# Reordering a pair of batches in a fused cross-attention and MLP block

### Which function is being tuned?

```python
xq = layer_norm(x, qn_w, qn_b)            # x: 32 x 256 x 256
ctx = layer_norm(context, cn_w, cn_b)     # context: 32 x 77 x 256
q = (xq @ q_w).reshape(B, N, H, D)        # 16 heads of 16
kv = (ctx @ kv_w).reshape(B, M, 2, H, D)
k, v = kv[:, :, 0], kv[:, :, 1]
attn = jnp.einsum('bnhd,bmhd->bhnm', q, k) * scale
attn = jnp.where(xa_mask[:, None, :, :], neg, attn)
attn = jax.nn.softmax(attn, axis=-1)
out = jnp.einsum('bhnm,bmhd->bnhd', attn, v).reshape(B, N, C)
x = x + out @ proj_w + proj_b
h = layer_norm(x, n2_w, n2_b)
h = jax.nn.gelu(h @ fc1_w + fc1_b, approximate=False) @ fc2_w + fc2_b   # 256 -> 1024 -> 256
return x + h
```

### Which lines change?

`body` of TensorE now begins with k's product and the first half of q's, right behind the last fc1 of the pair before; the second half of q's stands behind the first two scores, and steps of fc2 (or, in pair 0, warming matmuls) stand between the later scores, two more of them ahead of the last products with V than before. The context's transposes and their split stand one pair ahead, among the fc1 of the pair before, and the scale rows of x among the scores; x is scaled and split one pair ahead too, behind q's low part. For that h, the low part of q and the transposed shifts get memory of their own. q's high parts have a semaphore of their own, and the gather for the maxima waits for it alone. x is loaded at the start of a body. On GpSimd the rstd of x stands ahead of the low parts of the attention's output. Set-up ends with 13 warming matmuls where there were 8.

```diff
@@ -84,12 +84,14 @@
         xT_hi, xT_lo = sb("xT_hi", [P, KC, TN], F32R), sb("xT_lo", [P, KC, TN], F32R)
-        hT_hi, hT_lo = xT_hi, xT_lo
+        hT_hi, hT_lo = sb("hT_hi", [P, KC, TN], F32R), sb("hT_lo", [P, KC, TN], F32R)
         cT_hi, cT_lo = sb("cT_hi", [P, KC, NB * MX], F32R), sb("cT_lo", [P, KC, NB * MX], F32R)
+        oT_first = sb("oT_hi0", [P, G, N], F32R), sb("oT_lo0", [P, G, N], F32R)
         with ExitStack() as before_o:
-            q_hi, q_lo = (before_o.enter_context(nc.sbuf_tensor(n, [P, G, TN], F32R)) for n in ("q_hi", "q_lo"))
-        oT_hi = [sb(f"oT_hi{b}", [P, G, N], F32R) for b in range(NB)]
-        oT_lo = [sb(f"oT_lo{b}", [P, G, N], F32R) for b in range(NB)]
+            q_hi = before_o.enter_context(nc.sbuf_tensor("q_hi", [P, G, TN], F32R))
+        oT_second = sb("oT_hi1", [P, G, N], F32R), sb("oT_lo1", [P, G, N], F32R)
+        q_lo = sb("q_lo", [P, G, TN], F32R)
+        oT_hi, oT_lo = (oT_first[0], oT_second[0]), (oT_first[1], oT_second[1])
         k_hi, k_lo = sb("k_hi", [P, G, NB, MX], F32R), sb("k_lo", [P, G, NB, MX], F32R)
@@ -97,7 +99,7 @@
         shift = sb("shift", [P, H + 1, TT])
-        shiftT = cT_lo[0:(H + 1) * TT].rearrange("p k n -> p (k n)")[:, 0:P]
+        shiftT = sb("shiftT", [(H + 1) * TT, P], F32R)[:]
         QR = sb("QR", [RROWS, RG, TN], F32R)
@@ -187,7 +189,8 @@
         k_stored = sem("k_stored")
-        q_stored = sem("q_stored")
+        q_hi_stored = sem("q_hi_stored")
+        q_lo_stored = sem("q_lo_stored")
         v_mm = sem("v_mm")
@@ -226,7 +229,7 @@
 
-        QM_LOADS, QR_LOADS, K_STORES, Q_STORES = 6 * 16, 6 * 16, 2 * 16, 4 * 16
+        QM_LOADS, QR_LOADS, K_STORES, Q_STORES = 6 * 16, 6 * 16, 2 * 16, 2 * 16
         MASK_PARTS = 4
@@ -315,19 +318,24 @@
 
-            def store_q(j, g):
-                for part, src, done in ((0, q_hi, q_hi_done), (1, q_lo, q_lo_done)):
-                    sp.wait_ge(done, G * j + g + 1)
-                    sp.dma_start(qd[part, g * P:(g + 1) * P], src[:, g].bitcast(F32)).then_inc(q_stored, 16)
+            def store_q_high(j, g):
+                sp.wait_ge(q_hi_done, G * j + g + 1)
+                sp.dma_start(qd[0, g * P:(g + 1) * P], q_hi[:, g].bitcast(F32)).then_inc(q_hi_stored, 16)
+
+            def store_q_low(j, g):
+                sp.wait_ge(q_lo_done, G * j + g + 1)
+                sp.dma_start(qd[1, g * P:(g + 1) * P], q_lo[:, g].bitcast(F32)).then_inc(q_lo_stored, 16)
 
             def gather_q_for_maxima(j):
-                sp.wait_ge(q_stored, Q_STORES * (j + 1))
+                sp.wait_ge(q_hi_stored, Q_STORES * (j + 1))
                 sp.dma_start(QR[M:RROWS, 0:RG - 1].bitcast(F32),
...
                 sp.wait_ge(s_mm, PB * j)
+                sp.wait_ge(q_hi_stored, Q_STORES * (j + 1))
+                sp.wait_ge(q_lo_stored, Q_STORES * (j + 1))
                 for a, part in enumerate((0, 1, 0)):
@@ -354,9 +362,11 @@
             store_k(0)
-            store_q(0, 0)
-            store_q(0, 1)
+            store_q_high(0, 0)
+            store_q_low(0, 0)
+            store_q_high(0, 1)
             gather_q_for_maxima(0)
+            store_q_low(0, 1)
             gather_k_for_scores(sp, 0)
@@ -364,18 +374,19 @@
                 if ahead:
+                    load_xa(j + 2)
+                    load_xT(j + 2)
                     load_ctx(j + 2)
-                    load_xa(j + 2)
                 if prep:
                     store_k(j + 1)
-                    store_q(j + 1, 0)
+                    store_q_high(j + 1, 0)
+                    store_q_low(j + 1, 0)
                     gather_k_for_maxima(sp, j + 1)
-                    store_q(j + 1, 1)
+                    store_q_high(j + 1, 1)
                     gather_q_for_maxima(j + 1)
+                    store_q_low(j + 1, 1)
                     gather_k_for_scores(sp, j + 1)
                     gather_q_for_scores(j + 1)
-                if ahead:
-                    load_xT(j + 2)
                 if mlp:
@@ -469,10 +480,10 @@
                 add_proj_b(j, par)
+                if ahead:
+                    rstd_x(j + 2)
                 low_o(j, 0)
                 low_o(j, 1)
-                if ahead:
-                    rstd_x(j + 2)
                 rstd_h(j, 0)
@@ -517,7 +528,8 @@
                 act.wait_ge(q_mm, G * j + g + 1)
-                act.wait_ge(q_stored, Q_STORES * j)
+                act.wait_ge(q_hi_stored, Q_STORES * j)
+                act.wait_ge(q_lo_stored, Q_STORES * j)
                 act.activation(q_hi[:, g], Q[g][:], ACT.Identity, bias=bias[:, g:g + 1]).then_inc(q_hi_done, 1)
@@ -533,7 +545,8 @@
             def high_o(j, b, nxt):
-                act.wait_ge(q_stored, Q_STORES * nxt)
+                if b == 1:
+                    act.wait_ge(q_hi_stored, Q_STORES * nxt)
                 act.wait_ge(oT_done, NB * j + b + 1)
@@ -582,13 +595,12 @@
             def body(j, par, mlp, prep, ahead):
+                if prep:
+                    k_high(j + 1)
+                    q_high(j + 1, 0)
                 for p in range(PB):
                     exp(j, p)
-                    if prep and p == 3:
-                        k_high(j + 1)
-                    if prep and p == 5:
-                        q_high(j + 1, 0)
-                    if prep and p == 9:
+                    if prep and p == 1:
                         q_high(j + 1, 1)
@@ -648,7 +660,6 @@
                 dve.wait_ge(cT_mm, j + 1)
-                dve.wait_ge(shift_stored, 16 * j)
                 per_batch = cT_cols.rearrange("p k (b m) -> p (k b) m", m=MX)
@@ -658,7 +669,7 @@
                 dve.wait_ge(xs_done, KC * (j + 1))
-                dve.wait_ge(f1_mm, least(HC * (j - 1)))
+                dve.wait_ge(q_mm, G * j)
                 for k in range(KC):
@@ -817,21 +828,24 @@
             scale_x(1, SCALE_ROWS)
+            cT_split(1)
+            xT_split(1)
 
             def body(j, par, mlp, prep, ahead):
-                if prep:
-                    cT_split(j + 1)
-                    xT_split(j + 1)
                 if mlp:
                     g_low(j - 1, HC - 1)
+                if ahead:
+                    ln_stats(j + 2)
                 if prep:
...
                 if ahead:
-                    ln_stats(j + 2)
                     ln_moments(j + 2)
...
                     q_low(j + 1, 1)
+                if ahead:
+                    scale_x(j + 2, SCALE_ROWS)
+                    xT_split(j + 2)
                 o_tokens(j, 0)
@@ -873,7 +887,7 @@
                 if ahead:
-                    scale_x(j + 2, SCALE_ROWS)
+                    cT_split(j + 2)
                 for k in range(HC - 4, HC - 2):
@@ -1077,77 +1091,85 @@
             shift_transpose(0)
+            pe.wait_ge(xs_done, 2 * KC)
+            cT(1)
             pe.wait_ge(setup_done, ALL_READY)
             pe.wait_ge(shift_stored, 16)
-            keep_warm(F[0], 8)
+            keep_warm(F[0], 13)
 
...
 
-                pe.wait_ge(hT_lo_done, KC * j)
+                def fill(k):
+                    if mlp:
+                        fc2(j - 1, k // HC, k % HC)
+                    else:
+                        keep_warm(F[0], 1)
+
                 pe.wait_ge(v_done, j + 1)
                 if prep:
-                    pe.wait_ge(xs_done, KC * (j + 2))
-                    cT(j + 1)
-                    pe.wait_ge(shiftT_done, j + 1)
-                early = 3 if prep else HC - 2
-                ahead_of_scores = 0 if prep else 3
-                if mlp:
-                    for k in range(ahead_of_scores):
-                        fc2(j - 1, 0, k)
+                    k_proj(j + 1)
+                    pe.wait_ge(gelu_done, least(HC * j - 1))
+                    q_proj(j + 1, 0)
+                elif mlp:
+                    for k in range(3):
+                        fill(k)
                 scores(j, 0)
                 scores(j, 1)
-                if mlp:
-                    for k in range(ahead_of_scores, early):
-                        fc2(j - 1, 0, k)
+                if prep:
+                    pe.wait_ge(g_hi_done, least(HC * j - 2))
+                    q_proj(j + 1, 1)
+                elif mlp:
+                    for k in range(3, 6):
+                        fill(k)
                 scores(j, 2)
...
                 if prep:
-                    k_proj(j + 1)
+                    fill(0)
+                    fill(1)
                 scores(j, 4)
                 scores(j, 5)
-                if prep:
-                    pe.wait_ge(gelu_done, least(HC * j - 1))
-                    q_proj(j + 1, 0)
                 pe.wait_ge(gelu_done, HC * j)
...
                 attend(j, 1)
+                if prep:
+                    fill(2)
                 scores(j, 6)
...
                 if prep:
-                    q_proj(j + 1, 1)
+                    fill(3)
+                    fill(4)
+                if ahead:
+                    pe.wait_ge(k_lo_done, G * (j + 2))
```

(31 more changed lines are left out.)

### What did one profiled run look like?

How to read it: one execution, slowest core, us unless ns; L and a number is a source line. 1 busy time by engine, 2 the same in 40 slices (tenths; PEclk the granted TensorE clock), 3 DMA queues, 4 the chain that set the end, 5 groups by cost and what they waited for, 6 DMA issues and landing times.

```text
span 797.6 us, 16983 instructions
## 1 busy us (share of the span) xinstructions
PE 751.5 (94%) x5555; PEld 630.6 (79%) x5555; DVE 591.0 (74%) x1349; ACT 563.5 (71%) x783; POOL 181.6 (23%) x186
## 2 busy tenths in 40 slices
PE   5848899999999999999999999999999999999998
PEld 4735779788887978888797978879797888879687
DVE  4737777787787878778787878778777877868453
ACT  3617677787767777786777778677777778677832
POOL 3311214130321314031131412122141303112130
PEclk8659999999999999999999999999999999999999
DMA  8686849486685949577594948668494967749100
GB/s 263 162 113 156 120 142 138 148 142 149 145 136 158 154 126 142 139 152 142 149 151 138 134 134 156 135 155 138 146 140 149 139 147 145 132 125 132 32 27 28
DMA packets 93831, 108.87 MB, mean 136 GB/s; under 512 B 9316, under 2 KB 63832, under 8 KB 93784
## 3 DMA queue, kind: packets, MB, share of 16 engines
q1 hardware_dynamic: 93046, 107.94, 68.1%
q10 hardware_dynamic: 754, 0.53, 0.4%
HBM read 77.61 MB, written 30.83 MB: 136 GB/s over the span
## 4 chain that ended last, share of the span: by engine, by line
PE 46%; issue 22%; DMA 13%; DVE 9%; ACT 4%; POOL 3%; SPq 2%; POOLq 0%; DVEq 0%; ACTq 0%
PE A L895 12%; PE F L895 10%; PE ST L966 6%; PE A L975 5%; DMA xin<-in_x 4%; DVE shift L692 3%; DMA sd<-cT_lo 3%; DMA QM<-sd 2%; PE ST L948 2%; PE F L1020 2%; PE A L991 2%; PE F L1022 2%; PE F L1021 2%; DVE o_tok L740 2%; ACT g_hi L566 2%
## 5 line engine op out<-in xcount | busy, mean ns | idle before, releaser
L532 ACT ACTIVATE probs<-ST 78x512 f32<-78x512 f32 x256 | 137.7, 588 | 59.6 <-PE ST L966 55.5
L1020 PE MATMUL F<-w_hi,g_hi 128*128 128x256 f32 x480 | 138.5, 288 | 0.0
L1021 PE MATMUL F<-w_lo,g_hi 128*128 128x256 f32 x480 | 133.8, 279 | 0.0
L1022 PE MATMUL F<-w_hi,g_lo 128*128 128x256 f32 x480 | 133.8, 279 | 0.0
L618 DVE TENSOR_TENSOR g_lo<-g_f,g_hi 128x512 fp32r<-128x512 f32 x128 | 88.4, 690 | 40.8 <-ACT g_hi L566 38.0
L552 ACT ACTIVATE QM<-mask_u 77x2048 fp32r<-77x2048 uint8 x64 | 116.9, 1898 | 0.0
L445 POOL TENSOR_TENSOR xin<-xin,projb 128x1024 f32<-128x1024 f32 x16 | 38.2, 2388 | 313.8 <-DVE g_lo L618 299.4
L966 PE MATMUL ST<-QM,KM 127*78 127x256 f32 x512 | 94.8, 296 | 13.5 <-DMA QM<-sd 6.6
L966 PEld LDWEIGHTS ST<-QM,KM 127*78 127x78 f32 x512 | 58.7, 147 | 50.2 <-ACT probs L532 33.0
L1020 PEld LDWEIGHTS F<-w_hi,g_hi 128*128 128x128 f32 x480 | 90.3, 188 | 6.2 <-issue 6.2
L1021 PEld LDWEIGHTS F<-w_lo,g_hi 128*128 128x128 f32 x480 | 90.5, 189 | 0.0
(11 more groups left out here) (174 smaller groups left out, 1829.8 us busy)
## 6 DMA issues: line engine op xcount, KB each, us to landing
QM<-qd SPq DMA_DIRECT2D x48, 512.0 KB, 14.5
o_tok<-in_x SPq DMA_DIRECT2D x16, 512.0 KB, 4.1
xs<-in_xT SPq DMA_DIRECT2D x16, 512.0 KB, 17.9
qd<-q_hi SPq DMA_DIRECT2D x32, 256.0 KB, 2.1
qd<-q_lo SPq DMA_DIRECT2D x32, 256.0 KB, 2.0
xin<-in_x SPq DMA_DIRECT2D x16, 512.0 KB, 5.0
QR<-qd SPq DMA_DIRECT2D x16, 480.0 KB, 5.2
out<-xin SPq DMA_DIRECT2D x30, 256.0 KB, 8.9
```

The lines of the kernel that those rows point to most:

```text
L532: act.activation(probs[:, quad % NSLOT, 2 * (p % 2):2 * (p % 2) + 2], ST[p % 2][0:MX].rearrange("p (h n) -> p h n", n=N), ACT.Exp, scale=S ...
L1020: pe.matmul(dst, g_hi[:, k, tok], w2_hi[:, k], start=(k == 0), stop=False)
L1021: pe.matmul(dst, g_hi[:, k, tok], w2_lo[:, k], start=False, stop=False)
L1022: last = pe.matmul(dst, g_lo[:, k, tok], w2_hi[:, k], start=False, stop=(k == HC - 1))
```

### What were the times without the change?

| what | value |
|---|---|
| median of three runs | 801.95 us |
| the profiled execution's own time | 799.43 us |
| its span | 797.6 us |
| TensorE busy (matmul) | 751.5 us, 94% |
| TensorE busy (weight load) | 630.6 us, 79% |
| VectorE busy | 591.0 us, 74% |
| ScalarE busy | 563.5 us, 71% |
| GpSimd busy | 181.6 us, 23% |
| DMA moved | 108.87 MB, mean 136 GB/s |

### Faster or slower?

The edit cost 2.2% of the run time.

The changed kernel takes 816.99 us (median of four runs, 814.81 to 824.07) where the kernel before takes 801.25 us (median of four runs, one more than in the table above): a ratio of 1.0215, 95% interval 1.0144 to 1.0287. The forecast was 790 us, within 778 to 804. The kernel is slower, and by more than the range allowed.

The account below looks back on a forecast made before the run. The prediction took TensorE, busy 94% of the span, to bound the kernel. From 802 us it took 14 us for 14 pairs and added 2 us for warming matmuls: 790 us, 8 times in 10 within 778 to 804 us.

Parts of the forecast that it names:

- TensorE bounds the kernel, and the worth of the change is what TensorE waits: Steady state: TensorE busy 94% of the span, 45.8 us per pair; the change adds no work per pair.
- Both waits at the start of a pair: TensorE, after the context's transposes: 0.41 us for the shift rows and 0.33 us for the first exponential, both removed.
- k's and q's products fill ScalarE's table load: Start of a pair: some 2.7 us of products run while ScalarE finishes gelu and its 1.28 us table load.
- the later first exponential: ScalarE: k's and q's high parts come ahead of the first exponential, making it 1.3 us later than before.
- The 0.6 us of new waits expected at scores 3 to 5: TensorE's scores 3 to 5: about 0.6 us of new waits, the price of the later first exponential.
- 1.0 us gained per pair, 14 us in all: 0.5 us in each part of a pair, over the 14 pairs that prepare another behind them with fc2 to do.
- The first half: Up to the attention's end: fillers between later scores cover more of the exponentials, so attention ends 0.5 us earlier.
- The sum: Whole kernel: 802 - 14 + 2 = 790 us, from gains in the pairs and the cost at the head.
- The strongest way to the other side: Late x load, or VectorE's scaling and split of x, delays the output chain 1.5 us per pair; about 815 us.
- The named mechanism: Late x load or split holds the attention's third group of products and delays the output chain by 1.5 us per pair.
- a kernel slower by over 0.5%: Whole kernel against the one before: chance 0.16, beside 0.70 for faster by over 0.5% and 0.14 for within 0.5%.
- Set-up pays 2.2 us for five more warming matmuls: Head of the kernel: 13 instead of 8 warming matmuls, at 3.55 us for 8, cost 2.2 us more.

### Why was the prediction wrong?

**Main cause.** The measured outcome, +2.1%, comes from rstd of x arriving too late for its new place among the scores. The change loads the context behind two loads of x, whereas VectorE's statistics begin with the context; VectorE stood idle for it for 54.5 us over 14 pairs, and TensorE then waited 19.1 us for rstd in 13 of them. Of the 15.6 us by which the profiled span grew, 10.2 us lie in the 14 steps from pair to pair and 5.4 us ahead of the first transposes of h. With the context's load alone put first, the wait disappeared and the kernel took 791.3 us, 0.989 of the kernel before; with the load left last but the moments taken ahead of 1.3 us of other work on VectorE, it took 798.4 us, where the kernel before took 800.

**TensorE bounds the kernel, and the worth of the change is what TensorE waits.** Right. TensorE's matmuls were busy 94% of the span before, 93% after, and 96% with the context loaded first; the gains and the loss were found in its waits, and none of them in added work within a pair.

**Both waits at the start of a pair go, k's and q's products fill ScalarE's table load.** Right. The scores' matmuls stood idle for 13.5 us before and 2.9 us after, their weight loads for 50.2 and 33.7 us; of the latter the wait for the exponentials was 33.0 and 29.0 us, and 28.6 us with the context loaded first, so the later first exponential cost nothing in sum. The 0.6 us of new waits expected at scores 3 to 5 came: 0.28 and 0.27 us at scores 4 and 5, in the same pair of the changed kernel and with the context loaded first.

**1.0 us gained per pair, 14 us in all: 0.5 us by the end of the attention and 0.5 us behind it.** A pair became shorter only with the late load mended: then it took 45.09 us against 45.85, which is 0.76 us, or 10.6 us over 14 pairs. The first half missed even so, with 0.09 us gained by the end of the attention; behind it 0.67 us was gained. As the change was made, the part up to the end of the attention became 1.35 us longer and the rest 0.63 us shorter.

**The sum had no term for the path from the loads to the scale rows.** This is the step that failed. The prediction counted the matmuls and exponentials that were reordered and took it that what they read would be there. The transposes of rstd had moved about 29 us closer to the loads that they hang on: in the kernel before they came in fc1, 40 us after the context's load was issued (425.12 to 465.63 us), in the changed kernel 12 us after it (434.15 to 445.97). After the change five things stand in a row, the load of the context, the statistics, the low parts of k and q, the moments, rstd, and they ended 1.5 us late on average in the 13 pairs that waited. The term was 1.49 us per pair, by the two kernels that differ in the load's place alone, and it turned a gain of 0.76 us into a loss of 0.73.

**The strongest way to the other side: a late load, or late scaling and splitting of x, holds the attention and the output chain by 1.5 us per pair, 815 us.** Near in time by luck: 1.5 us in 14 pairs with the gains lost and 2.2 us of set-up added would give about 825 us. And it named the load of x, which was not late, and a later place. In the changed kernel the wait was one step earlier, at the transposes of rstd. The named mechanism did appear when those transposes were moved 1.8 us of work further back: the output's low part was late for the projection 29 times, 24.2 us in all, and the kernel took 819.2 us. The prediction gave a kernel slower by over 0.5% a chance of 0.16.

**Set-up pays 2.2 us for five more warming matmuls.** About right as a term: 2.13 us in the changed kernel's profile, but 1.3 and 1.9 us in two others with the same set-up, where the thirteen took 4.84 and 5.40 us. With eight again, 2.14 us were saved there and 0.85 us given back at the lower clock behind them. The profiled part ahead of the first transposes of h grew by 5.45 us, though; 1.57 us of that is the arrival of a weight load that varies by 2.1 us between profiles of kernels with the same set-up loads, 1.0 us comes behind the warming matmuls, and the cause of 0.76 us is open.

**The net.** Forecast -14 + 2 us. Measured in the profiles: +10.2 us in 14 pairs and +5.4 us ahead of them. With the context loaded first the kernel took 791.3 us, close to the 790 us forecast, yet not by the forecast's terms: in its profile the pairs gave 10.6 us instead of 14, and the part ahead of the first transposes of h cost 3.2 us instead of 2.

### What carries over to other kernels?

When a step is moved earlier, follow each of its inputs back to the load, engine by engine in program order, and set the time it arrives against the new time it is needed; here a sum of the reordered work alone left out the term that decided. Then order the loads by what is needed first through the longest path. And if a wait is moved rather than its cause, look for who else reads the late result: here it cost as much again on another path.

### What did the runs show of the hardware?

The time at which a 512 KB weight load at the start of the kernel had arrived was 11.20 to 13.29 us in six profiles whose set-up issues the same loads in the same order. ScalarE waits for it, and TensorE's first matmul with these weights came 7.4 to 8.0 us later in each, so such a difference may go into the time whole. In two profiles with one and the same set-up, the kernel before and that kernel with the context loaded behind x, the first transposes of h came at 87.73 and 90.49 us. One profile against another is not enough to read 2 us at set-up.

After TensorE had waited 7 to 10 us for the shifts, the granted clock stood at 0.50, the lower of its two levels (1.2 of 2.4 GHz). With TensorE busy nearly all the time from then on, it rose to the upper level 3.7 to 5.9 us behind the first warming matmul, in all eight profiles. In the two kernels that have k's product right behind 8 warming matmuls (3.54 and 3.55 us), matmuls at its start still took 0.42 us. With 13 they took 0.33 and 0.34 us in the changed kernel, and 0.28 us at most in three others. So the same 13 matmuls cost 4.84 to 5.68 us.
